# Self-attention in units: output projection one unit later, K and Q turned together, scores in two halves around the turn of P, and the low part of the output made by VectorE

## The diff under test

The output projection of a unit is applied one iteration later, between M1 and M2, so the loop has one iteration more. Q is turned directly behind K, in two turns with M2 between them. The scores are computed in two halves with the first turn of P (P0) between them; P1 follows the second half. The high part of P, which ScalarE made at the end of an iteration, is made in the next one, as is GpSimd's low part. The low part of the attention output is no longer made by a TensorE subtraction in PSUM and a second ScalarE read: VectorE subtracts the high part from PSUM, behind the sums of the softmax and ahead of the copy of the turned X. VectorE takes the result of the output projection near the start of its iteration; ScalarE splits streamed weights before it reads M2 and Q1, and reads P0 and P1 after Q1.

```diff
@@ -995,25 +995,24 @@
         flat = lambda ap: ap.rearrange("p h a f -> p h (a f)")
 
         def order_t(t, i):
-            out = ["K"] if has(t) else [None]
+            out = ["K", "Q0", "Q1"] if has(t) else [None] * 3
             out += ["P0", "P1"] if has(t - 1) else [None] * 2
-            out += ["Q0", "Q1"] if has(t) else [None] * 2
             return out + (["X"] if later(t + 2) else [None])
 
         def order_m(t, i):
-            out = [f"M{n}" for n in range(UCHUNKS)] if has(t + 1) else [None] * UCHUNKS
-            return out + (["W"] if has(t - 1) else [None])
+            m = [f"M{n}" for n in range(UCHUNKS)] if has(t + 1) else [None] * UCHUNKS
+            return m[:2] + (["W"] if has(t - 2) else [None]) + m[2:]
 
         T_READ = {"act": t_read_act, "dve": t_read}
-        turns = BankCount(order_t, units, 1, 2, emptier=lambda name: "dve" if name in ("Q0", "X") else "act")
+        turns = BankCount(order_t, units + 1, 1, 2, emptier=lambda name: "dve" if name in ("Q0", "X") else "act")
         M_READ = {"act": m_read_act, "dve": m_read}
-        projs = BankCount(order_m, units, 1, 2, emptier=lambda name: "act" if name in ("M0", "M1") else "dve")
+        projs = BankCount(order_m, units + 1, 1, 2, emptier=lambda name: "act" if name in ("M0", "M1") else "dve")
         block = ctx.enter_context(nc.Block())
         pieces = stream.shares(AFTER_CROSS, len(stream.pieces), range(-1, units))
 
...
@@ -1056,6 +1055,11 @@
 
             def tile(t):
 
+                if has(t - 1):
+                    u = t - 1
+                    pool.wait_ge(p_hi, 2 * u + 1)
+                    pool.tensor_tensor(p4[u % 2][:, :, 1, :], s_f[u % 2][:], p4[u % 2][:, :, 0, :], ALU.subtract).then_inc(p_lo, 1)
+
                 if has(t + 1):
                     u = t + 1
...
@@ -1082,11 +1086,6 @@
                     pool.wait_ge(p_invd, u + 1)
                     pool.tensor_tensor(s_f[u % 2][:], s_f[u % 2][:], p_scl[:].unsqueeze(2).broadcast_to([P, UK * BT, S]), ALU.mult).then_inc(p_nd, 1)
 
-                if has(t):
-                    u = t
-                    pool.wait_ge(p_hi, 2 * u + 1)
-                    pool.tensor_tensor(p4[u % 2][:, :, 1, :], s_f[u % 2][:], p4[u % 2][:, :, 0, :], ALU.subtract).then_inc(p_lo, 1)
-
                 if has(t + 1):
...
@@ -1119,8 +1118,11 @@
 
                 if has(t - 1):
                     u = t - 1
-                    act.wait_ge(p_lo, u + 1)
-                    act.activation(p4[u % 2][:, :, 3, :], p4[u % 2][:, :, 1, :], ACT.Copy).then_inc(p_lo2, 1)
+                    act.wait_ge(p_nd, u + 1)
+                    if has(u - 2):
+                        act.wait_ge(t_fill, turns.filled(u - 1, 0, "P1"))
+                    for part in (0, 2):
+                        act.activation(p4[u % 2][:, :, part, :], s_f[u % 2][:], ACT.Copy).then_inc(p_hi, 1)
 
                 if has(t + 1):
                     read_q(t, 1)
@@ -1132,9 +1134,12 @@
 
                 if has(t - 1):
                     u = t - 1
-                    wait(act, o_fill, UP * (u - 1))
-                    for n in range(2):
-                        read_turned(t, f"P{n}", pT[u % 2][:, 2 * n:2 * n + 2].rearrange("p k b n -> p (k b n)"))
+                    act.wait_ge(p_lo, u + 1)
+                    act.activation(p4[u % 2][:, :, 3, :], p4[u % 2][:, :, 1, :], ACT.Copy).then_inc(p_lo2, 1)
+
+                for n in pieces.get(t, ()):
+
...
@@ -1151,26 +1156,23 @@
 
                 if has(t - 1):
                     u = t - 1
-                    for n in range(UP):
-                        act.wait_ge(o_fill, UP * u + n + 1)
-                        if has(u - 2):
-                            act.wait_ge(m_fill, projs.filled(u - 1, 0, "W"))
-                        act.activation(oT[u % 2][:, 0, n], bank_o[n][:].rearrange("p b (g s) -> p g b s", g=AG), ACT.Copy).then_inc(o_hi, 1)
-                for n in pieces.get(t, ()):
-
-                    stream.high(act, n)
-
-                if has(t - 1):
-                    u = t - 1
-                    for n in range(UP):
-                        act.wait_ge(o_rest, UP * u + n + 1)
-                        act.activation(oT[u % 2][:, 1, n], bank_o[n][:].rearrange("p b (g s) -> p g b s", g=AG), ACT.Copy).then_inc(o_read, 1)
+                    wait(act, o_fill, UP * (u - 1))
+                    for n in range(2):
+                        read_turned(t, f"P{n}", pT[u % 2][:, 2 * n:2 * n + 2].rearrange("p k b n -> p (k b n)"))
 
                 if has(t):
...
                     act.wait_ge(s_sub, u + 1)
                     act.activation(s_f[u % 2][:], s_f[u % 2][:], ACT.Exp).then_inc(exp_done, 1)
 
+                if has(t - 1):
+                    u = t - 1
+                    for n in range(UP):
+                        act.wait_ge(o_fill, UP * u + n + 1)
+                        if has(u - 2):
+                            act.wait_ge(m_fill, projs.filled(u, 0, "W"))
+                        act.activation(oT[u % 2][:, 0, n], bank_o[n][:].rearrange("p b (g s) -> p g b s", g=AG), ACT.Copy).then_inc(o_hi, 1)
+
                 if has(t + 1):
                     u = t + 1
...
-
-                if has(t):
-                    u = t
-                    act.wait_ge(p_nd, u + 1)
-                    if has(u - 2):
-                        act.wait_ge(t_fill, turns.filled(u - 1, 0, "P1"))
-                    for part in (0, 2):
-                        act.activation(p4[u % 2][:, :, part, :], s_f[u % 2][:], ACT.Copy).then_inc(p_hi, 1)
 
...
@@ -1223,6 +1217,23 @@
                     dve.wait_ge(link_n, 2 * n + 2)
                     wait(dve, n_rs, n)
                     dve.tensor_scalar(n_r[:, 1:2], n_ag[:, 1:2], 1e-5, None, ALU.add).then_inc(n_msd, 1)
+
+                if has(t - 2):
+                    u = t - 2
+                    dve.wait_ge(m_fill, projs.filled(t, 0, "W"))
+                    if half(u):
+                        dve.wait_ge(m_read, projs.emptied(t - 1, 0, "W"))
+                    x_t = sb_x[:, u // HALVES, :]
+                    dve.scalar_tensor_tensor(out=x_t, in0=bank_m[projs.bank(t, 0, "W")][:, 0:HID], scalar=1 / (WS * APS), in1=x_t,
+                                             op0=ALU.mult, op1=ALU.add).then_inc(m_read, 1)
+
+                if has(t):
+                    u = t
+                    wait(dve, s_fill, u - 1)
+                    dve.wait_ge(t_fill, turns.filled(t, 0, "Q0"))
+                    src = bank_t[turns.bank(t, 0, "Q0")][:].rearrange("p (k g b s) -> p k b g s", k=2, g=AG, b=BT)
+                    dve.tensor_copy(qT[u % 2][:, 0], src[:, 0])
+                    dve.tensor_copy(qT[u % 2][:, 1], src[:, 1]).then_inc(t_read, 1)
 
                 if has(t + 1):
...
                 if has(t):
                     u = t
-                    wait(dve, s_fill, u - 1)
-                    dve.wait_ge(t_fill, turns.filled(t, 0, "Q0"))
-                    src = bank_t[turns.bank(t, 0, "Q0")][:].rearrange("p (k g b s) -> p k b g s", k=2, g=AG, b=BT)
-                    dve.tensor_copy(qT[u % 2][:, 0], src[:, 0])
-                    dve.tensor_copy(qT[u % 2][:, 1], src[:, 1]).then_inc(t_read, 1)
-
...
@@ -1266,12 +1269,6 @@
                     all_of = lambda ap: ap[:].rearrange("p h a f -> p (h a f)")
                     dve.tensor_tensor(all_of(qk_c[u % 2]), all_of(qk_c[u % 2]), all_of(qk_s[u % 2]), ALU.add).then_inc(rot_done, 1)
 
-                if later(t + LN):
-                    n = (t + LN) // HALVES - 1
-                    dve.wait_ge(n_rs, n + 1)
-                    wait(dve, n_lo, n)
-                    dve.tensor_scalar(n_x[:], sb_x[:, n + 1, :], n_ag[:, 0:1], n_r[:, 0:1], ALU.subtract, ALU.mult).then_inc(n_xd, 1)
-
                 if has(t):
                     u = t
                     dve.wait_ge(exp_done, u + 1)
@@ -1282,18 +1279,22 @@
...
                     dve.tensor_scalar(p_scl[:], p_inv[:], APS, None, ALU.mult).then_inc(p_invd, 1)
 
+                if has(t - 1):
+                    u = t - 1
+                    for n in range(UP):
+                        dve.wait_ge(o_hi, UP * u + n + 1)
+                        dve.tensor_tensor(oT[u % 2][:, 1, n], bank_o[n][:].rearrange("p b (g s) -> p g b s", g=AG), oT[u % 2][:, 0, n],
+                                          ALU.subtract).then_inc(o_read, 1)
+
+                if later(t + LN):
+                    n = (t + LN) // HALVES - 1
+                    dve.wait_ge(n_rs, n + 1)
+                    wait(dve, n_lo, n)
+                    dve.tensor_scalar(n_x[:], sb_x[:, n + 1, :], n_ag[:, 0:1], n_r[:, 0:1], ALU.subtract, ALU.mult).then_inc(n_xd, 1)
+
                 if later(t + 2):
                     dve.wait_ge(t_fill, turns.filled(t, 0, "X"))
                     dve.tensor_copy(nT[:].rearrange("p l d n -> p (l d n)"), bank_t[turns.bank(t, 0, "X")][:, 0:2 * DK * P]).then_inc(t_read, 1)
-
-                if has(t - 1):
-                    u = t - 1
```

(130 more changed lines are left out.)

## What the kernel has to compute

```python
def _L0_attn_ref(x, Wq, bq, Wk, bk, Wv, bv, Wo, bo, key_weights):
    q = (x @ Wq.T + bq).reshape(B, S, NUM_HEADS, HEAD_DIM).transpose(0, 2, 1, 3)
    k = (x @ Wk.T + bk).reshape(B, S, NUM_KV, HEAD_DIM).transpose(0, 2, 1, 3)
    v = (x @ Wv.T + bv).reshape(B, S, NUM_KV, HEAD_DIM).transpose(0, 2, 1, 3)
    q = apply_rope(q)
    k = apply_rope(k)
    qg = q.reshape(B, NUM_KV, GROUP, S, HEAD_DIM)
    scores = jnp.einsum('bkgsd,bktd->bkgst', qg, k) * SCALE
    scores = scores * key_weights.reshape(1, NUM_KV, GROUP, 1, 1)
    causal = jnp.tril(jnp.ones((S, S), bool))
    scores = jnp.where(causal, scores, -jnp.inf)
    a = jax.nn.softmax(scores, axis=-1)
    o = jnp.einsum('bkgst,bktd->bkgsd', a, v)
    o = o.reshape(B, NUM_HEADS, S, HEAD_DIM).transpose(0, 2, 1, 3).reshape(B, S, NUM_HEADS * HEAD_DIM)
    return o @ Wo.T + bo
x = x + _L0_xattn_ref(_layernorm(x), ...)
x = x + _L0_attn_ref(_layernorm(x, axis=-1), ...)
x = x + _L0_ffn_ref(_layernorm(x, axis=-1), ...)
```

## Baseline

| what | us |
|---|---|
| median of 3 runs (lowest, highest) | 561.12 (559.44, 564.7) |
| the profiled execution: its own time, and the span of its slowest core | 556.29, 554.6 |
| spans of the eight cores | 546.9 to 554.6 |
| self-attention, first projection to the end of the last | 327.4 to 477.9 |

### One profiled run, no edit

The page is one execution under the profiler, slowest core; times in us unless marked ns, Lnnn a source line. Parts: engine busy times, 40 slices in busy tenths (PEclk is TensorE's granted clock), DMA queues, the critical chain, the costliest instruction groups (busy, mean ns, idle before and its releaser), DMA issues. The chain is left out here.

```text
span 554.6 us, 8720 instructions; the slowest of 8 cores (546.9 to 554.6 us)
## 1 busy us (share of the span) xinstructions
PE 427.2 (77%) x3114; PEld 251.9 (45%) x3114; DVE 357.4 (64%) x680; ACT 307.4 (55%) x778; POOL 273.4 (49%) x252
## 2 busy tenths in 40 slices
PE   2564797879988799878996685687888956498995
PEld 0123354544655446544574552255545544344542
DVE  5567778878868886876846467764656763265222
ACT  4351566745757547665735205478787775325440
POOL 1283527945459456492513117646777551205431
PEclk9785898979999999998998689599999898779998
DMA  8733101111101001000000023122212110000001
GB/s 213 211 69 117 60 4 56 60 58 59 59 1 59 22 1 42 9 15 2 8 1 0 1 82 107 48 56 82 58 62 72 53 32 1 10 1 1 0 2 38
DMA packets 18552, 25.35 MB, mean 46 GB/s; under 512 B 2502, under 2 KB 13352, under 8 KB 18364
## 3 DMA queue, kind: packets, MB, share of 16 engines
q1 hardware_dynamic: 18508, 24.78, 15.2%
HBM read 22.97 MB, written 1.80 MB: 45 GB/s over the span
## 5 line engine op out<-in xcount | busy, mean ns | idle before, releaser
L781 PE MATMUL proj<-wkv_hl,c_hl 128*128 128x512 f16 x384 | 99.7, 399 | 25.5 <-DVE v_hl L556 17.6
L781 PEld LDWEIGHTS proj<-wkv_hl,c_hl 128*128 128x128 f16 x384 | 36.5, 101 | 66.1 <-issue 29.0
L378 POOL TENSOR_SCALAR k_ms<-k_ss 128x8 f32<-128x8 f32 x16 | 3.2, 198 | 94.6 <-ACT k_sq L430 94.2
L430 ACT ACTIVATE k_sq<-k_b 128x128 f16<-128x128 f32 x128 | 37.9, 303 | 9.1 <-DVE k_b L567 9.1
L441 ACT ACTIVATE late<-turn 128x512 f16<-128x512 f32 x32 | 17.7, 595 | 41.6 <-PE turn L773 41.2
L1569 POOL TENSOR_TENSOR m_h<-m_hf,m_h 128x512 f16<-128x512 f32 (+1 forms) x18 | 21.2, 1194 | 35.5 <-ACT m_h L1598 35.4
L824 PE MATMUL score<-kT,qT 128*128 128x257 f16 x192 | 28.2, 285 | 13.1 <-DVE kT L562 8.5
L398 POOL TENSOR_TENSOR p_f<-p_f,p_scl 128x1028 f32<-128x1028 f32 x16 | 30.4, 1901 | 16.1 <-DVE p_scl L675 16.1
L1327 PE MATMUL a_proj<-a_wqkv,nT 128*128 128x512 f16 x144 | 37.8, 402 | 0.0
L667 DVE TENSOR_TENSOR k_n<-k_b,k_r 128x1024 f32<-128x1024 f32 x16 | 32.0, 2001 | 8.8 <-POOL k_r L380 8.8
L781 PE MATMUL proj<-wq_hl,nT 128*128 128x512 f16 x96 | 27.3, 447 | 11.7 <-DVE wq_hl L141 5.3
(11 more groups left out here) (251 smaller groups left out, 1130.1 us busy)
## 6 DMA issues: line engine op xcount, KB each, us to landing
c_in<-in_ctx SPq DMA_DIRECT2D x16, 256.0 KB, 2.7
w_stage<-in_a_Wqkv SPq DMA_DIRECT2D x6, 512.0 KB, 3.6
w_stage<-in_Wo SPq DMA_DIRECT2D x4, 512.0 KB, 4.7
w_stage<-in_a_Wo SPq DMA_DIRECT2D x4, 512.0 KB, 4.5
a_v<-v_rows SPq DMA_DIRECT2D x32, 64.0 KB, 2.1
w_stage<-in_Wq SPq DMA_DIRECT2D x3, 512.0 KB, 8.4
biases<-in_bq SPq DMA_DIRECT2D x1, 1024.0 KB, 13.5
v_rows<-a_vhl SPq DMA_DIRECT2D x8, 128.0 KB, 1.8
```

The lines of the kernel that those rows point to most:

```text
L430: act.activation(k_sq[:, c, k * XD:(k + 1) * XD], k_b[:, c, k * XD:(k + 1) * XD], ACT.Square, accum_out=k_ss[:, c * XKV + k:c * XKV + k + ...
L781: ins = pe.matmul(out[0:a.shape[-1], 0:b.shape[-1]], a, b, start=(n == 0), stop=(n == len(terms) - 1))
```

## Measured

Slower: a run takes 1.6% more time than it did.

The changed kernel takes 568.4 us (median of 4 runs, 567.41 to 568.59); the kernel before, with the run beside it, 560.28 us (median of 4). The ratio is 1.0164, 95% interval 1.011 to 1.0217: slower, by 1.6%. In the profiled executions the spans of the eight cores went from 546.9 to 554.6 us to 558.1 to 565.6 us; the profiled slowest core is core 4 (before: core 2).

What follows compares the result with a forecast made beforehand. No engine is full; in-order waits bound the stretch. Units without a new tile gain, those with one pay back, so a pair stays near 32 us; edges give -3 us, clock risk is counted half: 560 us, range 553 to 567.

Steps and rivals of the forecast that it cites:

- no change in the likeliest case: Whole kernel: likeliest 560 us; chances within 1% 0.53, faster by over 1% 0.24, slower by over 1% 0.23.
- Units without a new tile at 13.9 us: Loop units that prepare no new tile: about 13.9 us against 15.2, without TensorE's subtraction (0.59 us) and some waits.
- Waits foreseen, for ScalarE's reads of Q1 and P: In a unit without a new tile, TensorE still waits for ScalarE's reads of Q1, P0, P1; 1.94 us for P0, P1.
- The wait for the turned input: Before M0 in every second unit: TensorE idle 4 us, twice; such a unit takes about 18 us against 16.5.
- the chain from the first read of the scores to M0: VectorE's path to the turned input's copy: grows from 4.5 to about 5.8 us, with 1.8 us of TensorE work beside it.
- The clock behind that wait: Matmuls behind the 4 us waits before M0 may run slow, about 3 us each; counted half.
- no wait before the output projection: Output projection, now behind M0 and M1: its old 0.81 us wait is taken away and no new one is priced.
- the 0.81 us that the projection waited in its old place: TensorE's wait before the output projection in the kernel before; the forecast says the change takes it away.
- The edges: Second iteration, drain and the rest around the changed stretch: -3 us in sum, if the clock holds.
- The second iteration, without a projection: Start of the loop: this iteration has no output projection, about -2 us.
- The drain: Loop's end: last scores about 2 us earlier, 0.8 us given back before the last P, 0.7 us saved behind it.
- The rival named: Both 4 us waits before M0 bring slow matmuls, about 3 us each, plus longer drain: 566 us; slower by over 1%: 0.23.

## Looking back

### Why the prediction was wrong

It forecast 560 us (553 to 567), no change in the likeliest case; the changed kernel took 568.4 us against 560.28, ratio 1.0164. The main cause is that TensorE, whose order was changed, came to wait for VectorE four times: twice 3.73 us before M0 for the turned input, and, on the slowest core, 3.84 and 3.11 us before the output projection; behind these waits the matmuls ran at half clock for a while. With two VectorE instructions placed earlier and the rest of the change kept (the normalisation of the next tile where it stood before the change, the copy of the turned input ahead of the rotation's sum, which is ahead of its old place too) the kernel took 0.9905 of the time before. So the places of these two cost 2.6%, more than the whole loss.

- **Units without a new tile at 13.9 us: reached, but only behind a long wait.** The iteration from 427.83 to 443.38 us took 15.55 us, of which about 2.2 were M0 and M1 at the lower clock (5.6 us instead of 3.4), so 13.4 at full clock. Waits foreseen, for ScalarE's reads of Q1 and P, remained: 0.5 and 0.75 us. But in the kernel with both instructions placed earlier, where no wait for the turned input was left, no iteration with a projection took less than 15.2 us (median of the cores). So 13.9 us is not shown as a pace that the kernel holds; an iteration that follows a long wait of TensorE may be short because the other engines got ahead in it.
- **The wait for the turned input: right in mechanism and size.** The forecast said 4 us, twice, since the projection no longer fills the time of VectorE's chain; it was 3.73 us, twice, and the chain from the first read of the scores to M0 took 5.7 us (5.8 forecast). With the copy moved ahead of the rotation's sum, the softmax sums and the low part, the kernel took 0.9996 of the time before, 1.7% less than the changed one; with the projection put back behind the sum of V it took 0.9914, and the two waits were 1.6 us in all.
- **The clock behind that wait: seen, but counted at half.** M0 and M1 took 6.0 and 5.6 us instead of 3.4, 4.8 us more in all; the granted clock was 0.50 through the first 5.5 us behind the first of these waits and 1.00 in the 10 us after them. The forecast counted 3 us, half of 6, though the one comparable wait of the kernel before, 5.24 us before the same matmuls, had been followed by six that took 2.74 us. The Trainium skill ("TensorE: Matmul & The Clock Gate", Part 1) states that TensorE's clock stands at either half or full, and rises only with activity; the windows' 0.50 and 1.00 agree.
- **The step that failed: no wait before the output projection.** The forecast takes away the 0.81 us that the projection waited in its old place and has no term for a wait in its new one, between M1 and M2; in a unit with a new tile it prices the 4 us before M0 and nothing else. But there the projection takes M0's PSUM bank, so it waits for ScalarE's read of M0; in program order that stands behind the high part of the next tile's normalised input; and that waits for VectorE's normalisation, which the diff moved behind the softmax sums and the low part. The price on the slowest core was 3.84 and 3.11 us of waiting and then 5.13 and 4.42 us for a projection of 2.78 us, 10.9 us in all; on six of the eight cores the second wait was only 1.52 us, with a full-speed projection behind it. So the two iterations that prepare a tile took 23.8 and 22.3 us and not 18. With the normalisation alone put back the ratio fell from 1.0164 to 1.0076, both long waits went, and the projection took 2.79 us.
- **A duration taken over unchanged.** The normalisation takes 0.41 us in the kernel before and 2.25 us in its new place. There it began 0.02 us after GpSimd's low part of q, 2.12 us long, and ended 0.15 us after it:

```profile
408.88 2.12 POOL L1092 TENSOR_TENSOR a_qhl<-a_qkc,a_qhl 128x1024 f16<-128x1024 f32 x1
408.90 2.25 DVE L1293 TENSOR_SCALAR a_n<-x_all,a_ag,a_r 128x256 f32<-128x256 f32 x1
```

So 1.84 us of the wait come, as it seems, from the overlap, which the new place makes. The Trainium skill ("SBUF — State Buffer", Who interferes with whom) says that VectorE and GpSimd share one pair of ports by an exclusive lock, so that one of them waits for the whole of the other's instruction; this pair of rows agrees, and no run here took GpSimd's instruction away.
- **The edges: forecast as -3 us in sum, and -3.1 us in the medians of the cores, but by luck, as its parts were off.** The second iteration, without a projection, was forecast to gain 2 us and gained 5.0 (5.5 on the slowest core, 17.6 to 12.1 us). The stretch ahead of it, from the first M0, had no term of its own and grew by 1.5 us. The drain was forecast to reach the last scores about 2 us earlier; from the last M0 to the last scores it took 27.4 us instead of 26.3, and to the end of the self-attention 42.7 instead of 42.3, on the slowest core 45.3 instead of 41.8. With no projections M left behind it, the projection of a unit waits straight for VectorE's low part, on the slowest core 2.27 and 1.99 us, and then takes 5.28 and 5.30 us at the lower clock, first ahead of the last K and Q and then ahead of the last P:

```profile
461.71 5.28 PE L1385 MATMUL a_proj<-a_wo,a_oT 128*128 128x256 f16 x24 [2.27 <-DVE a_oT L1286]
...
475.20 5.30 PE L1385 MATMUL a_proj<-a_wo,a_oT 128*128 128x256 f16 x24 [1.99 <-DVE a_oT L1286]
```

- **The rival named, 566 us by the clock behind both waits and a longer drain,** was close in time, but partly by luck: it had no term for the waits before the projection, 10.9 us on the slowest core, and none for the larger gain of the second iteration, which covered part of them.

The added work of VectorE, 1.28 us a unit, did not cause the loss by itself: it is there in the kernel of ratio 0.9905 too.

### What to carry to other kernels

When work is moved between iterations, ask two things of every place: what wait did the old one fill, and whose bank does the new one take. Follow that bank's reader through its whole program order on its own engine, for each kind of iteration; an instruction that runs only in some of them (here the normalisation of the next tile) can hold the reader up in those alone. And price a moved instruction by what will run beside it in its new place, and a wait on TensorE together with the slow matmuls that can follow it: here, on the slowest core, 14.4 us of long waits were followed by slow matmuls that cost 8.8 us more.

### What the runs showed of the hardware

- An f32 subtraction and multiplication by per-row values on VectorE, 128x256, took 0.41 us in its old place and 2.25 us when it began just after a GpSimd instruction of 2.12 us; the 2.25 us were the same in the changed kernel (twice), with the copy moved, and with the projection last, and it took 0.41 us wherever it stood ahead of the softmax sums. The low part of k (a_khl), on the same engine, took 0.68 us behind the stretched normalisation. Where it met GpSimd's low part of q itself it took 2.31 us in the changed kernel and 2.65 us with the normalisation put back.
- A wait of 3.11 us before the projection was followed by a projection of 4.42 us instead of 2.78. But the length of the wait alone does not decide it: on the slowest core of the kernel with only the copy moved, a wait of 2.76 us was followed by 2.79 us and one of 2.72 us by 4.45 us. And no long wait is needed: with the normalisation back, a chunk M ran at half speed (2.74 us instead of 1.47) with none ahead of it, and in the kernel before the change a projection took 4.42 us behind a wait of 0.63 us. What decides it within these iterations stays open.
